# Low parts of split weights: an accumulating DMA onto the negated high part, in place of GpSimd's subtraction

**Profiler page.** The page is one execution under the profiler, slowest core; times in us unless marked ns, Lnnn a source line. Parts: engine busy times, 40 slices in busy tenths (PEclk is TensorE's granted clock), DMA queues, the critical chain, the costliest instruction groups (busy, mean ns, idle before and its releaser), DMA issues.

```text
span 1621.1 us, 17260 instructions
## 1 busy us (share of the span) xinstructions
PE 1472.8 (91%) x6728; PEld 1078.7 (67%) x6743; DVE 883.8 (55%) x1456; ACT 458.3 (28%) x857; POOL 600.2 (37%) x364
## 2 busy tenths in 40 slices
PE   6998987899999999899998898889978889898998
PEld 3575654676778866699876758555756757564674
DVE  5542979992039999452425641742336674555314
ACT  0002654541037755245200012400202230341113
POOL 0000977770029988189500035300003930000443
PEclk9999998799999999989999599999989999998999
DMA  4334322424344435263403043023424101411400
GB/s 183 146 107 134 93 95 59 146 98 145 118 139 143 154 112 211 108 244 118 194 1 156 1 178 117 8 76 148 175 90 182 40 21 48 168 70 64 172 0 20
DMA packets 30466, 181.75 MB, mean 112 GB/s; under 512 B 4641, under 2 KB 5153, under 8 KB 13737
## 3 DMA queue, kind: packets, MB, share of 16 engines
q1 hardware_dynamic: 30384, 180.64, 31.0%
HBM read 167.25 MB, written 0.79 MB: 104 GB/s over the span
## 4 chain that ended last, share of the span: by engine, by line
PE 56%; issue 20%; DVE 17%; POOL 3%; ACT 2%; DMA 2%; SPq 1%; DVEq 0%; ACTq 0%; POOLq 0%
PE bank L535 15%; PE bank L426 7%; DVE arena L1171 4%; PE bank L341 4%; PE bank L342 4%; PE bank L343 4%; PE bank L1088 3%; PE bank L583 3%; DVE arena L1194 2%; PE bank L2822 2%; POOL later_weight_low L295 2%; PE bank L1974 1%; PE bank L877 1%; PE bank L1771 1%; PE bank L1792 1%
## 5 line engine op out<-in xcount | busy, mean ns | idle before, releaser
L535 PE MATMUL bank<-panel,arena 128*128 128x384 f32 x1248 | 428.5, 494 | 14.2 <-DVE arena L1425 8.0
L1153 POOL TENSOR_TENSOR arena<-arena 128x1536 f32<-128x1536 f32 (+1 forms) x96 | 323.0, 3387 | 221.4 <-ACT arena L1123 220.7
L535 PEld LDWEIGHTS bank<-panel,arena 128*128 128x128 f32 x1248 | 238.4, 193 | 167.9 <-issue 8.5
L426 PE MATMUL bank<-arena,panel 128*128 128x256 f32 x1044 | 251.1, 385 | 5.2 <-DVE arena L2646 1.9
L1123 ACT ACTIVATE arena<-bank 128x512 f32<-128x512 f32 x384 | 203.4, 601 | 138.7 <-PE bank L1088 81.8
L426 PEld LDWEIGHTS bank<-arena,panel 128*128 128x128 f32 x1044 | 199.2, 192 | 40.2 <-DVE arena L2646 2.1
L1171 DVE TENSOR_REDUCE arena<-arena 128x32 f32<-128x2048 f32 x96 | 219.4, 2286 | 4.4 <-POOL arena L1153 1.1
L684 POOL TENSOR_TENSOR small_g<-small_g,exponents 128x2 f32<-128x2 f32 (+1 forms) x12 | 15.3, 1276 | 515.8 <-DVE small_g L740 515.7
L1088 PE MATMUL bank<-gate_pairs,gate_stack 128*128 128x512 f32 x384 | 157.3, 502 | 23.8 <-ACT arena L1123 13.4
L295 POOL TENSOR_TENSOR later_weight_low<-panel,later_weight_high 128x384 fp32r<-128x384 f32 x108 | 118.5, 1133 | 51.2 <-ACT later_weight_high L289 51.2
L1088 PEld LDWEIGHTS bank<-gate_pairs,gate_stack 128*128 128x128 f32 x384 | 74.7, 198 | 62.5 <-ACT arena L1123 17.0
(11 more groups left out here) (371 smaller groups left out, 2249.7 us busy)
## 6 DMA issues: line engine op xcount, KB each, us to landing
panel<-in_panels SPq DMA_DIRECT2D x128, 1152.0 KB, 6.9
row_pair<-in_rows SPq DMA_DIRECT2D x15, 384.0 KB, 8.2
row<-in_rows SPq DMA_DIRECT2D x12, 384.0 KB, 6.8
gate_stack<-query_high SPq DMA_DIRECT2D x32, 96.0 KB, 2.2
gate_stack<-query_low SPq DMA_DIRECT2D x32, 96.0 KB, 2.1
gate_stack<-node_high SPq DMA_DIRECT2D x16, 192.0 KB, 2.7
gate_stack<-node_low SPq DMA_DIRECT2D x16, 192.0 KB, 3.2
arena<-in_x SPq DMA_DIRECT2D x2, 768.0 KB, 4.7
```

Of the source, the lines that this page charges most:

```text
L426: mm = pe.matmul(ps, w[:, c, o * P:(o + 1) * P], x[:, c, :], start=start, stop=stop)
L535: mm = pe.matmul(ps, x[:, c, t * P:(t + 1) * P], w[:, c, :], start=start, stop=stop)
L1153: pool.tensor_tensor(z, z, q, ALU.mult).then_inc(*self.multiplied[i].by)
```

**Starting point.**

- Time, median of 3 runs: 1624.37 us (1622.3 to 1626.17)
- Profiled execution: 1622.93 us, its span 1621.1 us
- Mean granted TensorE clock: 0.951
- PE busy: 1472.8 us (91%)
- DVE busy: 883.8 us (55%)
- ACT busy: 458.3 us (28%)
- POOL busy: 600.2 us (37%)
- Split-weight subtractions (L295): 218.9 us of POOL, 204 instructions
- DMA: 181.75 MB, mean 112 GB/s

**Task.**

```python
# layer 0, feed-forward: eight experts, all computed, combined by the two best gates
h = gelu(xn @ w1[e] + b1[e])          # w1[e]: 768 x 384
y = y + combine[:, e:e+1] * (h @ w2[e] + b2[e])   # w2[e]: 384 x 768
# layers 1, 2 and 3, feed-forward: softmax attention, its query, key and value
q, k, v = xn @ Wq + bq, xn @ Wk + bk, xn @ Wv + bv   # each W: 768 x 768
```

**Modification.** ScalarE makes a second pass that writes the negated high part into the low buffer. GpSimd then issues one DMA that adds the float32 panel to it in place, SBUF to SBUF, with a completion semaphore for each buffer; TensorE waits for that semaphore, and the panel's slot is free for the next load when it has risen.

```diff
@@ class SplitPanel
         self.high, self.low, self.before = buffers.take(self)
-        self.high_ready, self.ready, self.used = lane.mark("A"), lane.mark("P"), None
-        self.load.freed = self.ready
+        self.high_ready, self.negated, self.used = lane.mark("A"), lane.mark("A"), None
+        self.load.freed = self.ready = buffers.completed(self)
 
     def round(self, act):
         act.wait_ge(*self.load.at)
         if self.before is not None:
             act.wait_ge(*self.before.used.at)
         act.activation(self.high, self.load.ap, ACT.Copy).then_inc(*self.high_ready.by)
+        act.wait_ge(*self.high_ready.at)
+        act.activation(self.low, self.high, ACT.Copy, scale=-1.0).then_inc(*self.negated.by)
 
     def subtract(self, pool):
-        pool.wait_ge(*self.high_ready.at)
-        for c in range(KC):
-            cut = slice(c * COLS, (c + 1) * COLS)
-            ins = pool.tensor_tensor(self.low[:, cut], self.load.ap[:, cut], self.high[:, cut], ALU.subtract)
-        ins.then_inc(*self.ready.by)
+        pool.wait_ge(*self.negated.at)
+        pool.dma_start(self.low.bitcast(F32), self.load.ap, accum_op=ALU.add, max_dma_last_dim=4608).then_inc(self.ready.sem, 16)

@@ class SplitBuffers
-    def __init__(self, pairs):
-        self.pairs, self.last, self.n = pairs, [None] * len(pairs), 0
+    def __init__(self, pairs, sems):
+        self.pairs, self.sems, self.last, self.n = pairs, sems, [None] * len(pairs), 0
...
+    def completed(self, user):
+        n = self.n - 1
+        i = n % len(self.pairs)
+        return Load(user.low, None, self.sems[i], n // len(self.pairs) + 1, None)
```

More of the change, by code:

```diff
@@ L2710, in build @@
             later_buffers = SplitBuffers([(rounded(f"later_weight_high{i}", 6 * COLS),
-                                           rounded(f"later_weight_low{i}", 6 * COLS)) for i in range(2)])
+                                           rounded(f"later_weight_low{i}", 6 * COLS)) for i in range(2)],
+                                         [sem(f"later_low{i}_summed") for i in range(2)])
             later_high = rounded("later_input_high", UNIT)
@@ L2947, in build @@
         t0 = join(None, [gnn_out.done])
-        expert_buffers = SplitBuffers(weight_parts)
+        expert_buffers = SplitBuffers(weight_parts, [sem(f"low{i}_summed") for i in range(3)])
         first_experts = PanelParts(S, k, [PANELS["l0_w1"], PANELS["l0_w1"] + 1, PANELS["l0_w2"]], expert_buffers,
```

**Predicted.** Latency from a freed buffer to a usable low part, 13.3 us against 8.0, was taken as what matters, with TensorE waiting or nearly so. 1624.4 + 10.5 + 6 + 1 + 8 - 2 gave about 1648; predicted 1650 us, range 1626 to 1705.

**Effect.** Change in run time: +4.8%.

The changed kernel took 1700.62 us (median of 4 runs, 1699.27 to 1702.0) against 1623.34 us for the kernel before beside it (median of 4 runs): ratio 1.0477, 95% interval 1.0465 to 1.049. On a second chip it was 1702.32 against 1622.96 us, ratio 1.0488 (1.0461 to 1.0515). It is 77 to 79 us slower.

The account below looks back on a forecast made before the run.

Parts of the forecast that it names:

- the experts' term: Layer 0's experts: buffer cycle 19.7 us against 19.1 available, 0.6 us in five cycles, ScalarE queueing, later first matmul: +8 us.
- ScalarE's second pass: Where panels are split: a pass of about 2.1 us added to latency, and 2 us more before the experts' first matmul.
- The accumulate lands in about 9 us: Each split panel's adding DMA: 5.6 us transfer, 2.2 fixed, about 1 GpSimd issue; 9 us, uncertain from 7 to 14.
- Layer 1's query, key and value: Layer 1's stage, two buffers: the waits for the third and fifth panel each grow by 5.3 us, +10.5 us.
- Layer 3: Layer 3's query, key and value: low part needed 10.2 us after a buffer came free; two waits of 3.1 us, +6.
- Layer 2: Layer 2's query, key and value: the head norms hide nearly all the added latency, +0 to 2 us.
- VectorE gives back 2 us: VectorE, rid of GpSimd's subtractions beside it, may give back 2 us.
- a way to a faster kernel: DMA takes 5 us, VectorE's long passes run faster; latency 9.3 us, hidden but in layer 1: about 1619 us; faster 0.10.

**Why the direction was right and the size wrong.**

The forecast was 1650 us, 26 slower; measured were 77 to 79 us, near the top of the range. The main cause: a float32 accumulate of a 1,152 KB panel occupies the 16 DMA engines for 6.4 us, twice a load's 3.2 us, on engines that already carry the loads, and TensorE waits for it, where GpSimd's 5.9 us of subtraction had used no DMA engine. With the addition taken out of the DMA and a plain copy left in its place, the slowdown fell from 4.8% to 1.9%, about 46 us less. The steps of the forecast that failed are three: the experts' term (+8 us, measured +33), which counted the DMA's latency and not the engines' time; ScalarE's second pass, some 6 us by the forecast's terms and 22 measured; and the clock behind waits, which stood in no term, though 23.7 of the 81.0 us by which the four stages grew are TensorE's longer busy time for the same products (321.6 us in place of 297.9).

The total splits in three, by the ratio of each run to the kernel before beside it. ScalarE's negating pass alone, with GpSimd adding, cost 22 us (1641.96 us, ratio 1.0136). The DMA in place of GpSimd's work, with most loads of split panels cut to a twelfth of their bytes, cost 21 us more (1664.38 us, ratio 1.0268). The full loads beside the accumulates cost the last 34 to 36 us; the same cut of the loads in the kernel before changes nothing (1623.24 against 1622.96 us). The order of subtraction may move a few microseconds between parts; it wasn't tried in another order.

Point by point:

- **The accumulate lands in about 9 us: right where it is alone.** Without a load beside it, it landed in 8.6 us. In the experts the median was 12.3 us and the largest 27.7; with the loads cut the median there was 9.3 us. The Trainium skill, page DMA: Bandwidth & Descriptors, section "Issuing engines are not separate DMA queues", says that DMAs issued by different engines end on the same 16 DMA engines and interleave; the trace agrees: over the experts' products the accumulates took 70.3% and the loads 30.2% of the engines' time, which fills them.
- **The experts: +8 us, measured +33.** This step failed. It priced latency alone (a buffer's cycle of 19.7 us against 19.1 available) and never summed the engines' time: 6.4 us of accumulate and 3.2 of load make 9.6 us per panel, where TensorE had used one in 6.36. DMA ran at 46% of its time before and was full after; the products took 8.4 us a panel (134.8 us over 16), less than 9.6, as part of the 16 panels' traffic fell outside this stretch (it held 17.57 MB of accumulates and 15.95 MB of loads, and 16 panels are 18.9 MB of each). Ahead of the first product the forecast had 2 us; it was 11, because the first three accumulates were issued into a burst of loads and landed after 17.5, 23.5 and 27.7 us. With GpSimd's subtraction, and no second ScalarE pass, for the nine panels split ahead of the stages, the kernel took 1676.6 us, 22 us less by its ratio. Of the 11 us, up to 4.9 are ScalarE's second pass, as the last point says.
- **Layer 1's query, key and value: +10.5 us, measured +19.** The two waits that were there were to grow by 5.3 us each, and grew by 5.2 and 4.3: from 1.7 us each to 6.9 and 6.0, behind accumulates that landed in 8.7 us. Two new ones, of 0.6 and 3.8 us, came behind accumulates that landed in 11.9 and 13.2 us. In all that is 17.3 us, against 3.4 before. What was missing is the clock: the granted clock over these products fell from 1.00 (2.4 GHz) to 0.81, a mixture with 1.2 GHz, and the same 290 matmuls were busy 46.1 us in place of 39.6.
- **Layer 3: +6 us, measured +23.** The two waits came out as forecast, 6.3 us in all against 6.2. But the lead-in grew by 9.9 us: TensorE waited 7.6 us ahead of the products of an adapters' matrix (384 KB), and its busy time there rose by 4.4 us at a clock of 0.72 in place of 0.92. The landing of that matrix is not shown; a load of the same size, issued 0.5 us behind it in the same queue, landed after 27.1 us where before it was 16.0. And behind the waits the clock was low: after the 3.15 us wait that ended at 1603.5 the next 10.3 us ran at 0.54, as the row below shows, and that panel took 14.6 us (ScalarE's rounding behind it at 1618.13 less 1603.54) where it had taken 10.2. This 3.15 us wait cost 7.5; the two together cost 13.2 (products of 74.1 us in place of 60.9), twice what was forecast.
- **Layer 2: up to 2 us, measured +5.8.** The lead-in took 2.8 us of it and the products 3.0, so what the forecast said to be hidden mostly was. Ahead of the first product TensorE waited 5.8 us in place of 1.6: the first accumulate, issued beside loads at 1286.9 us, landed after 11.0 us.
- **VectorE gives back 2 us: not shown.** Its long passes did run faster without GpSimd beside them (1.76 us in place of 2.5 in layer 2), but layer 2 still took longer, and no run isolates what they gave.
- **ScalarE's second pass: priced at 2.1 us per wait on it, and 2 us before the experts.** Alone it cost 22 us (the kernel with this pass and GpSimd adding took 1641.96 us). Besides the longer latency it held back the rounding of the stage's own input, which is behind it in ScalarE's program: 4.4 us later, and TensorE's first product at 698.4 us in place of 693.6; and in layer 1 it too left TensorE at a lower clock, 0.90 in place of 1.00, with 43.5 us busy in place of 39.6.

Windows of the changed kernel, layer 3, cut at the waits (start and end, length, busy time and count of TensorE, its weight loads, VectorE, ScalarE and GpSimd, then the granted clock, the share of the DMA engines, and GB/s):

```profile
1579.90:1603.50 23.60, 20.50 (x134) 16.45 (x133) 3.33 (x7) 7.23 (x4) 1.20 (x1) 0.98 0.35 76
1603.50:1613.80 10.30, 10.26 (x42) 8.75 (x42) 0.48 (x1) 1.27 (x1) 1.20 (x1) 0.54 0.66 116
1613.80:1631.30 17.50, 14.46 (x91) 11.28 (x90) 2.42 (x5) 7.17 (x4) 1.19 (x1) 0.97 0.38 67
```

The second row is the stretch behind the wait: 42 matmuls, all of it busy, at 0.54 of the clock.

The forecast named a way to a faster kernel, a DMA that takes 5 us like a plain load. The plain copy comes near it, with 5.5 us unloaded, and even that kernel was 1.9% slower (1652.94 us).

**What to carry to other kernels.**

Before work is moved from a compute engine to a DMA, sum the DMA engines' time per period of the stage with all traffic in it, not only one transfer's latency: 6.4 + 3.2 us against a period of 6.36 us says here that the DMA engines will be full. Look separately at the first transfers of a stage, which are issued into the prefetch burst. Price each new wait of TensorE with what the clock loses behind it, and ask what stands behind an added pass in the same engine's program.

**What the runs showed of the hardware that was not expected.**

- A float32 accumulate from SBUF to SBUF took the DMA engines twice what the plain copy of the same bytes took: 6.4 against 3.2 us of all 16, and 8.6 against 5.5 us to landing when alone. The fit for a DMA in the Trainium skill, page DMA: Bandwidth & Descriptors, section "Anatomy of one DMA — SWDGE (gpsimd) path" (2.0 us and the bytes at 436 GB/s), would give an estimated 4.7 us for one of 1,152 KB; the copy came near it with 5.5 us, the accumulate with 8.6 did not.
- GpSimd was held 1.2 us by each issue of such an accumulate, and 0.7 us by that of the copy.
- In layer 2, VectorE's multiply and subtract passes over 128 x 1536 took 1.76 us with GpSimd idle, and 2.5 us beside its subtractions; one over 128 x 24 took 0.18 in place of 0.91 us. No run isolates what that was worth. Before, then after:

```profile
1264.70 0.91 DVE L2421 TENSOR_SCALAR small_g<-small_g 128x24 f32<-128x24 f32 x1
1265.65 2.50 DVE L2422 TENSOR_TENSOR arena<-arena,small_g 128x1536 f32<-128x1536 f32 x1
```

```profile
1315.18 0.18 DVE L2425 TENSOR_SCALAR small_g<-small_g 128x24 f32<-128x24 f32 x1
1315.39 1.76 DVE L2426 TENSOR_TENSOR arena<-arena,small_g 128x1536 f32<-128x1536 f32 x1
```
